# Second graph layer started ten steps earlier in a fused two-layer graph and expert kernel

## Chip, cores and metric

One NeuronCore of a Trainium2 chip runs the whole kernel in one launch. The metric is the device time of one execution in microseconds; the median of three runs before the change is 906.31 us (906.22 to 906.37). Engine names: PE is the tensor engine, DVE the vector engine, ACT the scalar engine, POOL GpSimd, SP the engine that issues most DMAs.

## The reference

`x` is (8, 1024, 128): eight graphs of 1024 nodes, held as T = 64 tiles of 128 rows, 8 tiles a graph. Four residual layers follow each other. The third, the second graph layer, is what the change touches:

```python
x = x + L0_gnn(layernorm(x), adj)     # adjacency matmul, 128->512, RMS norm, SiLU, 512->128
x = x + L0_ffn(layernorm(x))          # 8 experts, top 2 of each row, gathered into tiles of 512 rows
x = x + L1_gnn(layernorm(x), adj):
    xn = (x - mu) * rsqrt(var + eps) * gamma + beta
    A_norm = s_out[:, :, None] * adj * s_in[:, None, :]
    neighbor = (I - A_norm) @ xn
    pre = xn @ W_self + neighbor @ W_neigh
    return softplus(pre)
x = x + L1_ffn(layernorm(x))          # per tile one of 16 experts: 128->256, two 256->256 layers, 256->128
```

## The kernel before, in words

The five engines each run their own list of instructions, written out by hand, and meet at semaphores. The order of the lists comes from pipelines of numbered steps: at a step, each stage works on the tile that is its lag behind. `tile(k)` in the code is the tile whose lag is k, or nothing. There are four pipelines.

- Stage A, the first graph layer and the routing of the experts, over 64 tiles.
- Stage B, the expert steps, over NT = 46 tiles of 512 sorted rows, 49 steps with their lags (LAG_B = 3). In each step PE transposes a tile (L781), multiplies it by one expert's first weights (L793) and, three steps later, its second (L809). ACT applies Gelu (L821) and casts (L826). DVE copies the transposes (L833), takes the low half of the hidden values (L837) and adds the bias on the way out (L846). SP loads rows, loads weights and stores the output rows.
- Stage C, the second graph layer, over 64 tiles. Its parts by their lag in steps: POOL fetches the two expert results of each row with an indirect DMA, two per tile (L997, lag 0; before every eighth tile it copies the graph's row numbers, L993, into one of two sets of places, and for that it waits until the graph two before has been combined). The front, from lag FRONT on, works on a graph in eight steps: DVE adds the weighted expert results to x for half a graph (L1062, parts 0 and 2), takes statistics (L1071, L1076, parts 1 and 3), POOL makes the reciprocal root (L981, L983, part 3), DVE normalises in two passes (L1084 and L1091, parts 4 and 5), ACT scales by s_in (L1125, part 6), and PE transposes the normalised tiles (L1196) for ACT to copy (L1117). From lag MAIN on PE aggregates: per step two of the eight 128-row blocks of a half graph against 512 columns (L1170), into one PSUM bank. After four steps a half is done, DVE scales it by s_out (L1038, lag MAIN + 4) and frees the bank. PE then multiplies by the two weights (L1186, L1187, lag MAIN + 5), ACT computes the logarithm of the softplus in three functions, with two table loads (L1135, L1137, L1141, lags MAIN + 9 and + 10), DVE adds (L1043, L1048, lags MAIN + 11 and + 12).
- Stage D, the last expert layer, over 64 tiles, from step D_START = MAIN + 13 of C on. DVE takes statistics (L1211, L1222) and normalises (L1226), POOL makes the reciprocal root (L1235, L1237), PE transposes (L1279) and multiplies (L1262, L1272, L1285), ACT copies and applies Relu (L1244, L1253), DVE adds the shared weights to the routed ones (L1218) and the result to x (L1207).

Stages C and B are merged at their seam. The first MAIN steps of C (0 to MAIN - 1) are emitted inside the last MAIN expert steps, on DVE, ACT and PE each behind the expert step's own instructions: C_START = 49 - MAIN is the expert step in which C's step 0 is emitted. The steps from MAIN on run in `merged`, one loop for C and D. In it PE emits D before C, DVE the parts of C behind MAIN, then D, then the front, and ACT the front, then D, then the softplus. POOL has its own list without the expert steps: in each step first D's root, then the front's root if it is due, then the step's two gathers. SP loads the adjacency of graph 0 during the expert steps, and that of graph 1 when all expert outputs are stored, as its place in memory holds the expert steps' tiles until then.

C's and D's transposes share one PSUM bank (7). `c_transposes_before` and `d_transposes_until` count how many transposes of the other kind stand ahead, so that each waits for the copies of the other.

The lags and what follows from them stand together:

```python
FRONT, MAIN = TB, 2 * TB          # TB = 8
LAG_C = MAIN + 12
D_START = LAG_C + 1
LAST = D_START + T + LAG_D
C_START = NT + LAG_B - C_BEGUN    # C_BEGUN = MAIN
```

Of the kernel before, what the change touches and what calls it, by code (L numbers as in the profile page):

```python
# [33 lines left out]
B, N, D = 8, 1024, 128  # L34
T = B * N // P
TB = N // P
# [52 lines left out]
def is_tile(t, n):  # L89

    return t is not None and t.n == n


def at_least(eng, sem, n):

    if n > 0:
        eng.wait_ge(sem, n)
# [13 lines left out]
def build(nc, inp, out):  # L111
    with ExitStack() as ctx:
# [3 lines left out]
        def sem(name):  # L116
            return ctx.enter_context(nc.semaphore(name))
# [160 lines left out]
        d_zt = sem("d_zt")  # L278
# [599 lines left out]
        zTD = wc([2, D])  # L878
        wr = wc([WRR, L1, HB * HE])

        FRONT, MAIN = TB, 2 * TB
        C_AGG, C_TR, C_O0, C_O1 = 0, 7, 2, 3
        D_TR, D_O, D_H = 7, 1, (4, 5, 6)
        LAG_C = MAIN + 12
# [18 lines left out]
        def b_is_over(eng, q):  # L903
            for k in range(YO):
                eng.wait_ge(b_store[q][k], 16 * len([t for t in range(N0S[q], N0S[q] + NTS[q]) if t % YO == k]))

        def halves_of(graphs):

            return 2 * graphs

        def c_transposes_before(step):

            return len([g for g in range(B) for h in range(2) if FRONT + g * TB + 6 + h < step])

        def d_transposes_until(step):

            return min(max(step - D_START - 2 + 1, 0), T)

        def slot_of(g):

            return 1 - g % 2
# [102 lines left out]

        def emit_c_dve(tile):
            V, dve = nc.vector, nc.vector
            if is_tile(tile(1), 0):
                dve.wait_ge(c_st, 1)
                V.tensor_copy(srow[0:T], ps[0:T, C_TR, 0:P]).then_inc(c_stc, 1)
            if (t := tile(MAIN + 4)) and t.n % HALF == 0:  # L1030
                half = t.n // HALF
                h = half % 2
                if t.n == 0:
                    b_is_over(dve, 1)
                dve.wait_ge(c_agg, half + 1)
                dve.wait_ge(c_sb[t.g % 2], 16 * (t.g // 2 + 1))
                at_least(dve, c_pre, t.n - TB + HALF)
                V.tensor_tensor(aggTs[:, h], ps[:, C_AGG], sB[:, t.g % 2, h * HALF * D:(h + 1) * HALF * D], ALU.mult).then_inc(c_scale, 1)  # L1038
            if (t := tile(MAIN + 11)) and t.n % HALF == 0:
                half = t.n // HALF  # L1040
                h = half % 2
                dve.wait_ge(c_ln, half + 1)
                V.scalar_tensor_tensor(soft[:, h], ps[:, C_O0 + h], 0.0, soft[:, h], ALU.max, ALU.add).then_inc(c_sp, 1)  # L1043
            if (t := tile(MAIN + 12)) and t.n % HALF == 0:
                half = t.n // HALF
                dve.wait_ge(c_sp, half + 1)
                xg = x[:, t.n:t.n + HALF, :].rearrange("p t d -> p (t d)")
                V.tensor_tensor(xg, xg, soft[:, half % 2], ALU.add).then_inc(c_x, 1)  # L1048
# [46 lines left out]
        def emit_begun_dve(tile):  # L1095
            emit_c_dve(tile)
            emit_front_dve(tile)
# [12 lines left out]

        def emit_front_act(tile):
            S, act = nc.scalar, nc.scalar
            if (t := tile(FRONT + 1)) and t.n % TB >= 6:
                h = t.n % TB - 6
                act.wait_ge(c_tr, halves_of(t.g) + h + 1)
                at_least(act, c_pre, (t.g - 1) * TB)
                S.copy(xnT[:, t.g % 2, h * HALF * D:(h + 1) * HALF * D], ps[:, C_TR]).then_inc(c_tc, 1)  # L1117
            if (t := tile(FRONT)) and t.n % TB == 6:
                par, n0 = t.g % 2, t.n - 6
                act.wait_ge(c_xn, t.g + 1)  # L1120
                at_least(act, c_agg, halves_of(t.g - 1))
                if t.g == 0:
                    act.wait_ge(c_factors, 1)
                for k in range(TB):
                    ins = S.activation(xsC[:, par, k], xnC[:, k], ACT.Copy, scale=s_in[:, n0 + k:n0 + k + 1])  # L1125
                ins.then_inc(c_xs, 1)
# [24 lines left out]

        def emit_c_pe(tile):
            M, pe = nc.tensor, nc.tensor
            if is_tile(tile(0), 0):
                pe.wait_ge(c_factors, 1)
                pe.wait_ge(r_pad, PH)
                M.transpose(ps[0:T, C_TR, 0:P], s_out_neg[:], ident[:]).then_inc(c_st, 1)
            if t := tile(MAIN):
                par, i = t.g % 2, t.n % TB
                h, j = i // HALF, i % HALF  # L1160
                half = halves_of(t.g) + h
                if t.n == 0:
                    pe.wait_ge(b_zt, NT)
                if j == 0:
                    pe.wait_ge(c_xs, t.g + 1)
                    pe.wait_ge(c_adj[slot_of(t.g)][h], (t.g // 2 + 1) * (HALF * 16))
                    at_least(pe, c_scale, half)
                agg = ps[:, C_AGG].rearrange("p (i q) -> p i q", i=HALF)
                for m in (2 * j, 2 * j + 1):
                    mm = M.matmul(agg, xsC[:, par, m], adjT[:, slot_of(t.g), h * HALF:(h + 1) * HALF, m * P:(m + 1) * P],  # L1170
                                  start=(m == 0), stop=(m == TB - 1))
                if j == HALF - 1:
                    mm.then_inc(c_agg, 1)
            if t := tile(MAIN + 5):
                par, i = t.g % 2, t.n % TB
                h, j = i // HALF, i % HALF
                half = halves_of(t.g) + h
                if t.n == 0:
                    pe.wait_ge(b_f32, NT)
                    pe.wait_ge(c_tc, 2)  # L1180
                if j == 0:
                    pe.wait_ge(c_scale, half + 1)
                    at_least(pe, c_sp, half - 1)
                    pe.wait_ge(c_tc, halves_of(t.g) + 2)
                o = ps[:, C_O0 + h, j * D:(j + 1) * D]
                M.matmul(o, xnT[:, par, i * P:(i + 1) * P], wsn[:, 0], start=True, stop=False)  # L1186
                M.matmul(o, aggTs[:, h, j * P:(j + 1) * P], wsn[:, 1], start=False, stop=True).then_inc(c_pre, 1)  # L1187
            if (t := tile(FRONT)) and t.n % TB >= 6:
                h = t.n % TB - 6
                pe.wait_ge(c_xn, t.g + 1)  # L1190
                if t.g == 0 and h == 0:
                    pe.wait_ge(c_stc, 1)
                at_least(pe, c_tc, halves_of(t.g) + h)
                at_least(pe, d_zt, d_transposes_until(t.n + FRONT))
                for k in range(HALF):
                    mm = M.transpose(ps[:, C_TR, k * P:(k + 1) * P], xnC[:, h * HALF + k], ident[:])  # L1196
                mm.then_inc(c_tr, 1)
# [452 lines left out]
```

## Time and profile before

| | |
|---|---|
| median of 3 runs | 906.31 us |
| the profiled execution | 902.83 us |
| its span, first to last instruction | 900.9 us |
| PE busy | 794.9 us (88% of the span) |
| DVE busy | 637.4 us (71%) |
| ACT busy | 559.0 us (62%) |
| POOL busy | 510.3 us (57%) |
| mean granted clock of PE | 0.975 of full speed |
| POOL's gathers, 128 | 148.9 us busy, 1163 ns each |

The profiled execution is 3.48 us below the median of the runs. Busy shares are averages over stages with different limits; the page cuts the span into 40 slices of 22.5 us and gives each engine's busy share in tenths:

```profile
PE   1999988999889997887999857699999999999987
...
DVE  4558888878888776885777955686767676645653
ACT  1647775777567776655668522457676666666674
POOL 1324787888678777584057087787666674211220
```

### The profile page before, as it was taken

The page shows a single profiled execution, that of the slowest core. Times are in us where ns is not written, and L with a number is a line of the kernel's source. Part 1 is how long each engine was busy: PE and PEld are TensorE (multiplying, and loading weights), DVE is VectorE, ACT ScalarE, POOL GpSimd, SP SyncE. Part 2 cuts the span into 40 slices and gives each one's busy share as a digit, 9 for nine tenths or more (in the row PEclk, how much of TensorE's full clock was granted, in tenths as well). Part 3 has the DMA queues.
Part 4 walks back from the last instruction along what each step waited for, and adds up shares of the span by engine and source line. Part 5 has one row for each costly group of instructions (what it writes and reads, how often), then busy time and mean ns, then how long its engine had stood idle before and what let it go on. Part 6 is the DMA issues. An engine that isn't in the chain of part 4 may idle for free.

```text
span 900.9 us, 22491 instructions
## 1 busy us (share of the span) xinstructions
PE 794.9 (88%) x6665; PEld 653.0 (72%) x6665; DVE 637.4 (71%) x2253; ACT 559.0 (62%) x1232; POOL 510.3 (57%) x696
## 2 busy tenths in 40 slices
PE   1999988999889997887999857699999999999987
PEld 1788877888778885665777533477778787778886
DVE  4558888878888776885777955686767676645653
ACT  1647775777567776655668522457676666666674
POOL 1324787888678777584057087787666674211220
PEclk9889999999999999999999997999999999999999
DMA  9740615143236205687888767876777776534454
GB/s 370 295 188 2 254 51 211 43 200 139 103 141 206 77 31 161 203 260 233 253 233 235 217 203 252 278 245 221 262 237 244 244 263 232 170 97 133 120 171 132
DMA packets 107322, 171.40 MB, mean 190 GB/s; under 512 B 10788, under 2 KB 73828, under 8 KB 105668
## 3 DMA queue, kind: packets, MB, share of 16 engines
q1 hardware_dynamic: 99012, 153.18, 50.7%
q0 software_dynamic: 8192, 16.79, 5.8%
q8 instruction: 56, 0.92, 0.4%
q14 instruction: 62, 0.51, 0.2%
HBM read 134.51 MB, written 29.39 MB: 182 GB/s over the span
## 4 chain that ended last, share of the span: by engine, by line
PE 52%; POOL 12%; DVE 12%; issue 9%; ACT 6%; DMA 5%; SPq 2%; ACTq 1%; DVEq 0%; POOLq 0%
PE ps L1272 10%; PE ps L1170 8%; PE ps L1560 6%; PE ps L793 5%; PE ps L809 5%; POOL expert_rows L535 4%; PE ps L1582 3%; PE ps L1570 2%; PE ps L1262 2%; PE ps L1285 2%; POOL work L997 2%; PE ps L781 2%; ACT tables L1253 2%; DMA x<-in_x 2%; PE ps L1576 1%
## 5 line engine op out<-in xcount | busy, mean ns | idle before, releaser
L997 POOL DMA_INDIRECT work<-expert_out,work x128 | 148.9, 1163 | 40.6 <-issue 32.0
L535 POOL DMA_INDIRECT expert_rows<-work x128 | 135.1, 1055 | 42.1 <-issue 28.9
L1560 PE MATMUL ps<-work,adjT 128*128 128x129 f32 x1024 | 133.5, 285 | 13.2 <-DVE work L1368 13.2
L1170 PE MATMUL ps<-adjT,work 128*128 128x512 f32 x256 | 125.3, 615 | 14.9 <-DVE work L1038 14.9
L1272 PE MATMUL ps<-tables,espace 128*128 128x128 f32 x1024 | 132.8, 276 | 2.2 <-ACT tables L1253 1.2
L1560 PEld LDWEIGHTS ps<-work,adjT 128*128 128x128 f32 x1024 | 124.6, 198 | 13.2 <-issue 13.2
L1272 PEld LDWEIGHTS ps<-tables,espace 128*128 128x128 f32 x1024 | 124.3, 192 | 3.1 <-issue 1.8
L1253 ACT ACTIVATE tables<-ps,btab 128x128 f32<-128x128 f32 x256 | 79.6, 366 | 21.8 <-issue 12.2
L821 ACT ACTIVATE adjT<-ps,eb 128x512 f32<-128x512 f32 x92 | 58.3, 684 | 53.0 <-PE ps L793 51.4
L1235 POOL TENSOR_SCALAR work<-work 128x1 f32<-128x1 f32 x64 | 21.8, 341 | 120.7 <-DVE espace L1226 66.2
L1218 DVE TENSOR_TENSOR espace<-espace,ws 128x512 f32<-128x512 f32 x128 | 81.9, 680 | 9.2 <-DMA espace<-in_wr 9.2
L1170 PEld LDWEIGHTS ps<-adjT,work 128*128 128x128 f32 x256 | 45.1, 195 | 50.7 <-issue 50.2
L809 PEld LDWEIGHTS ps<-work,adjT 128*128 128x128 f16 x1104 | 65.7, 98 | 15.3 <-issue 3.4
L1505 ACT ACTIVATE work<-work 128x512 f32<-128x512 f32 x64 | 40.4, 632 | 57.7 <-DVE work L1420 57.5
L793 PE MATMUL ps<-adjT,espace 128*128 128x512 f16 x276 | 68.6, 386 | 7.4 <-issue 6.0
L809 PE MATMUL ps<-work,adjT 128*128 128x128 f16 x1104 | 69.6, 220 | 3.8 <-issue 2.5
L1582 PE MATMUL ps<-w,work 128*128 128x128 f32 x512 | 70.3, 282 | 1.6 <-DVE x L1429 1.6
L1570 PE MATMUL ps<-w,work 128*128 128x512 f16 x192 | 53.3, 386 | 20.8 <-DVE work L1420 20.3
L1513 ACT ACTIVATE work<-adjT 128x1024 bf16<-128x1024 f32 x64 | 66.8, 1044 | 0.0
L1582 PEld LDWEIGHTS ps<-w,work 128*128 128x128 f32 x512 | 64.7, 198 | 1.7 <-issue 1.7
L1436 DVE SCALAR_TENSOR_TENSOR work<-work,epsx,ps 128x128 f32<-128x128 f32 (+1 forms) x128 | 38.6, 343 | 37.4 <-PE ps L1560 37.2
L1244 ACT COPY espace<-ps 128x128 f32<-128x128 f32 x64 | 16.8, 263 | 75.8 <-PE ps L1279 75.7
(192 smaller groups left out, 1755.6 us busy)
## 6 DMA issues: line engine op xcount, KB each, us to landing
adjT<-in_adjT SPq DMA_DIRECT2D x65, 512.0 KB, 5.1
espace<-in_wr SPq DMA_DIRECT2D x64, 512.0 KB, 4.3
adjT<-in_adjT SPq DMA_DIRECT2D x7, 4096.0 KB, 14.6
adjT<-expert_rows SPq DMA_DIRECT2D x46, 256.0 KB, 3.0
expert_out<-work SPq DMA_DIRECT2D x46, 256.0 KB, 3.5
work<-espace SPq DMA_DIRECT2D x46, 128.0 KB
expert_rows<-work SPq DMA_DIRECT2D x18, 256.0 KB, 3.3
espace<-s_out_rows SPq DMA_DIRECT2D x8, 512.0 KB, 5.6
```

The costliest lines, as they stand in the source:

```text
L535: G.indirect_dma_start(xs_rows, bass.IndirectOffsetOnAxis(slot[:, ring, k, i:i + 1], 0), zhl[:, ring, i, :], None).then_inc(r_scat[phase(t ...
L793: mm = M.matmul(ps[:, 1 + 2 * (t.n % 2) + c, 0:TS], ew1[:, bass.ds(e * 2 + w, 1), c * P:(c + 1) * P].rearrange("p a b -> p (a b)"), zTb[:, ...
L809: mm = M.matmul(ps[:, 5 + t.n % 2, s * D:(s + 1) * D], hhl[:, t.n % 3, a, c * TS + s * P:c * TS + (s + 1) * P], w2t[:, t.n % W2R, k * D:(k ...
L997: G.indirect_dma_start(yg[:, par, i, k, :], None, y_rows[q], bass.IndirectOffsetOnAxis(places[:, par, i, k:k + 1], 0)).then_inc(c_gath[par ...
L1170: mm = M.matmul(agg, xsC[:, par, m], adjT[:, slot_of(t.g), h * HALF:(h + 1) * HALF, m * P:(m + 1) * P], start=(m == 0), stop=(m == TB - 1))
L1218: V.tensor_tensor(w, w, ws[:, l * HB:(l + 1) * HB], ALU.add).then_inc(d_weff[l], 1)
L1253: ins = S.activation(hD[l][:, t.s % 2, c * P:(c + 1) * P], ps[:, D_H[l], c * P:(c + 1) * P], ACT.Relu, bias=bias)
L1272: mm = M.matmul(ps[:, D_H[l + 1], c * P:(c + 1) * P], wr[:, t.n % WRR, l, k * HE + c * P:k * HE + (c + 1) * P], hD[l][:, t.s % 2, k * P:(k ...
L1513: S.activation(junk_n.rearrange("p (a b) -> p a b", b=P), adjT[:, p, :, i * P:(i + 1) * P], ACT.Identity, accum_out=dout[:, t.n:t.n + 1]). ...
L1560: mm = M.matmul(ps[:, t.s % 2, 0:D + 1], adjT[:, p, i, m * P:(m + 1) * P], xn[:, p * TB + m, :], start=(m == 0), stop=(m == TB - 1))
L1570: M.matmul(bank, aggT[:, t.s % 2, a], w1[:, w], start=(n == 0), stop=False)
L1582: M.matmul(ps[:, 6, 0:D], sT[:, t.s % 2, c * P:(c + 1) * P], w2[:, c, :], start=(c == 0), stop=False)
```

## The change

FRONT goes from 8 to 12 and MAIN from 16 to 26. So the last 26 expert steps carry steps of C instead of 16, and C_START goes from 33 to 23. A new constant TURN = FRONT + 4 = 16 is the lag base of the xn transposes on PE and their copies on ACT, which had FRONT. Ahead of the first aggregation there are now the fronts of graphs 0 (steps 12 to 18) and 1 (steps 20 to 26, the last part, on ACT, in the first merged step); before it was graph 0's alone (8 to 14), with graph 1's in steps 16 to 22, beside the aggregation of graph 0. The s_out transpose and its copy go from steps 0 and 1 to 10 and 11, and stay in the same expert steps. The calls that prepare stage C on DVE and ACT are tied to C_START and come ten expert steps earlier. D_START goes from 29 to 39. No instruction is added or removed.

```diff
-        FRONT, MAIN = TB, 2 * TB
+        FRONT, MAIN = TB + 4, 3 * TB + 2
+        TURN = FRONT + 4
...
-            return len([g for g in range(B) for h in range(2) if FRONT + g * TB + 6 + h < step])
+            return len([g for g in range(B) for h in range(2) if TURN + g * TB + 6 + h < step])
...
-            if is_tile(tile(1), 0):
+            if is_tile(tile(11), 0):
                 dve.wait_ge(c_st, 1)
...
-            if (t := tile(FRONT + 1)) and t.n % TB >= 6:
+            if (t := tile(TURN + 1)) and t.n % TB >= 6:
                 h = t.n % TB - 6
                 act.wait_ge(c_tr, halves_of(t.g) + h + 1)
...
-            if is_tile(tile(0), 0):
+            if is_tile(tile(10), 0):
                 pe.wait_ge(c_factors, 1)
...
-            if (t := tile(FRONT)) and t.n % TB >= 6:
+            if (t := tile(TURN)) and t.n % TB >= 6:
                 h = t.n % TB - 6
                 pe.wait_ge(c_xn, t.g + 1)
...
-                at_least(pe, d_zt, d_transposes_until(t.n + FRONT))
+                at_least(pe, d_zt, d_transposes_until(t.n + TURN))
```

## Rows read from the trace of the kernel before

**Rows 1.** The page: the chain that ended last, shares by engine.

```profile
PE 52%; POOL 12%; DVE 12%; issue 9%; ACT 6%; DMA 5%; SPq 2%; ACTq 1%; DVEq 0%; POOLq 0%
```

**Rows 2.** By stage: start:end, length, busy per engine, clock, DMA share, GB/s.

```profile
457.00:494.00 37.00, 36.10 (x430) 27.52 (x428) 27.69 (x36) 28.92 (x38) 29.15 (x23) 1.00 0.81 235
...
517.00:528.00 11.00, 6.96 (x90) 5.48 (x88) 9.84 (x24) 6.64 (x14) 10.12 (x4) 1.00 0.29 82
528.00:546.00 18.00, 7.29 (x20) 3.12 (x18) 7.71 (x34) 0.59 (x1) 12.80 (x15) 0.80 0.92 322
...
593.00:850.00 257.00, 249.12 (x1697) 203.44 (x1696) 170.68 (x555) 170.05 (x461) 132.40 (x176) 1.00 0.63 206
```

**Rows 3.** Waits from 480 to 600 us: total us, times, longest.

```profile
POOL work L981 <- DVE work L1076: 25.9, 3, 23.3
```

**Rows 4.** Order of time, DVE: start us, us, work [idle before <-releaser].

```profile
541.80 2.31 DVE L1062 SCALAR_TENSOR_TENSOR x<-work,gw,x 128x128 f32<-128x128 f32 x8 [9.64 <-DMA work<-expert_out,work]
```

**Rows 5.** Chain in order of time, 500 to 600 us: start, us.

```profile
523.26 3.40 POOL work L997
```

**Rows 6.** Order of time, POOL, beside the expert steps.

```profile
458.76 1.95 POOL L997 DMA_INDIRECT work<-expert_out,work  x1 [0.31 <-issue]
461.02 0.95 POOL L997 DMA_INDIRECT work<-expert_out,work  x1 [0.30 <-issue]
...
516.67 0.21 POOL L981 TENSOR_SCALAR work<-work 128x8 f32<-128x8 f32 x1 [23.28 <-DVE work L1076]
...
519.90 3.05 POOL L997 DMA_INDIRECT work<-expert_out,work  x1 [0.19 <-issue]
```

**Rows 7.** Order of time, PE: aggregation and the first transpose L1279.

```profile
528.26 7.03 PE L1170 MATMUL ps<-adjT,work 128*128 128x512 f32 x16
546.44 6.63 PE L1170 MATMUL ps<-adjT,work 128*128 128x512 f32 x8 [11.14 <-DVE work L1038]
...
571.32 1.95 PE L1170 MATMUL ps<-adjT,work 128*128 128x512 f32 x4 [3.72 <-DVE work L1038]
...
581.55 0.30 PE L1279 MATMUL ps<-ident,espace 128*128 128x128 f32 x1 [3.07 <-ACT work L1117]
...
585.36 1.94 PE L1170 MATMUL ps<-adjT,work 128*128 128x512 f32 x4
```

**Rows 8.** Order of time, DVE, expert steps with graph 0's front.

```profile
458.66 1.23 DVE L837 TENSOR_TENSOR adjT<-adjT 128x1024 f16<-128x1024 f32 x1 [0.20 <-issue]
...
501.47 2.31 DVE L1062 SCALAR_TENSOR_TENSOR x<-work,gw,x 128x128 f32<-128x128 f32 x8
...
506.03 0.86 DVE L1071 BATCH_NORM_STATS2 work<-x 128x6 f32<-128x128 f32 x4
...
518.69 2.18 DVE L1084 SCALAR_TENSOR_TENSOR work<-x,work,lng 128x128 f32<-128x128 f32 x8
...
522.52 2.18 DVE L1091 SCALAR_TENSOR_TENSOR work<-work,lng 128x128 f32<-128x128 f32 x8
```

**Rows 9.** Order of time, POOL, from 546 us to the expert layer's tiles.

```profile
546.14 1.67 POOL L983 TENSOR_TENSOR work<-work,mhalf 128x8 f32<-128x8 f32 x1
548.00 1.08 POOL L997 DMA_INDIRECT work<-expert_out,work  x1 [0.19 <-issue]
...
561.43 0.98 POOL L997 DMA_INDIRECT work<-expert_out,work  x1 [0.79 <-POOL work L993]
...
578.65 0.25 POOL L1235 TENSOR_SCALAR work<-work 128x1 f32<-128x1 f32 x1
...
582.11 0.26 POOL L1235 TENSOR_SCALAR work<-work 128x1 f32<-128x1 f32 x1
```

**Rows 10.** Waits of PE from 593 to 850 us: total, times, longest.

```profile
PE ps L1279 <- ACT work L1117: 6.3, 5, 1.6
```

**Rows 11.** Order of time, ACT, the step of the xn transposes.

```profile
655.37 2.43 ACT L1125 ACTIVATE work<-work,s_in 128x128 f32<-128x128 f32 x8
...
659.51 1.28 ACT L1141 ACT_TABLE_LOAD   x1
```

## The prediction, made before the change was run

> **What bounds the kernel now.** I read the page first (40 slices, chain by engine), then the table by stage, the waits between 480 and 600 us, the chain in order of time there, and last the order of single instructions on each engine. The page gives PE 52% of the chain, POOL 12% and DVE 12% [rows 1]. The table by stage tells where: from 593 to 850 us PE is busy 249.12 of 257 us, but from 517 to 528 it loses 4.0 and from 528 to 546 us 10.7 us, and POOL is busy 12.80 of 18.00 in that second piece [rows 2]. That is the seam between the expert steps and the second graph layer, the place of the change. The order of time on PE shows two holes, 11.14 and 3.72 us, released by DVE's scaling L1038 [rows 7]. That is queued behind the combination L1062 of graph 1, which waited 9.64 us for gathers [rows 4]. The chain in order of time runs over POOL there, gathers L997 one after another [rows 5]. POOL is late because at its step 11 it sat 23.28 us waiting for the statistics of graph 0 [rows 6]; its three such waits come to 25.9 us [rows 3]. The holes are what the change can win: 14.9 us, plus the half clock: eight matmuls took 6.63 us behind the hole where sixteen took 7.03 us before it [rows 7], so 3.1 us more (the mean granted clock of that stage was 0.80, against 1.00 in the stages around it [rows 2]: 1.2 GHz just after PE had idled, 2.4 GHz before and later).
>
> **Steps.** C step s is numbered as in the code; m = s - MAIN counts from the first aggregation, so that the two kernels can be laid over each other. The number of m steps is the same. Against m, moved earlier are: combine, statistics and normalisation (s = 12.. instead of 8.., so 6 steps earlier in m), transposes of xn (2 steps), and POOL's gathers (10 steps). Against the expert steps, PE's s_out transpose stays where it is; the preparation of DVE moves ten expert steps forward (494 to about 461 us), where its inputs are there, at no cost, and so does the Exp of ACT with its two table loads.
>
> **1. What goes.** Graph 1 is combined and normalised before m = 0, so L1038 at m = 4 is no longer behind a gather that has just been issued. Both holes and the half clock go [rows 7]. So does 3.07 us ahead of the first layer-step transpose L1279 [rows 7], as the xn transposes of graph 2 come two steps earlier.
>
> **2. What the expert steps get.** A front is 2.31 x 2 (combine), 0.86 x 2 (statistics), 2.18 + 2.18 us [rows 8], with the short aggregations of the statistics some 11.4 us of DVE per graph, on an engine already busy 27.69 of 37 us there [rows 2], that is 2.6 us (L846, L833, L837) of each step of 3.3 us (eleven steps in 37 us). Two fronts instead of one lie there now. Graph 0's combination, at 501.47 us [rows 8] in expert step 41, moves six steps back to about 482; the xn of graph 0 (L1091) is reached after five steps of 2.6 and 9.2 us of front, at 504. There it waits for POOL's power, 509.2 by the sum below, and is done at 511.4. Steps 41 to 46 follow with 3.3, 3.3, 4.9, 3.9, 4.9 and 3.2 us (base or 2.6 plus the front's part; the last has no tile to split): 534.9. One L837 and one step's L809 (1.5 us) later PE begins m = 0, at about 538 instead of 528.26 us [rows 7]. By itself this costs the end nothing if something else is later at m = 16; it is.
>
> **3. POOL's queue, the term that decides.** POOL runs gathers and the power of the normalisation in one order. Its first work for the expert layer's tiles (L1235, s = D_START) stood behind 29 tiles of gathers; now it stands behind 39. It gains the 23.28 us of waiting and pays 20 gathers. Worked out from 493.4 us, the end of its eleventh tile [rows 6], which doesn't move: 56 gathers of 1.26 us each (0.95 and 0.30 or 0.31 of issue [rows 6]) are 70.6 us; three powers for graphs 0 to 2, 1.67 us and with L981 and the gaps about 2.2 us each [rows 9], 6.6 us; three copies of places, 0.20 us and 0.79 of waiting for it [rows 9], 3.0 us; and gathers that meet DVE's L837 take 1.95 us instead of 0.95 [rows 6, 8], about 0.85 us more on average, and once in each of the some ten expert steps left: 8.5 us. Sum 88.7, so L1235 starts at 582.1 instead of 578.65 [rows 9]. The same sum for the kernel before, from 516.67 (36 gathers 45.4, three powers 6.6 and 1.1 for the one beside L837, two copies 2.0, 4.5 for the stretched gathers of 3.05 and 3.40 us, 2.6 of the other waits [rows 3, 5, 6]), gives 578.9 for 578.65.
>
> Then a new neighbour: with FRONT = 12 the power for graph 3 falls into POOL's step 39, which is now D_START. In the kernel before no such power lay between the first tiles. L1235 of the second tile starts 1.1 + 2.2 + 2.6 + about 0.1 us after the first, at 588.1, before 582.11 [rows 9]. DVE has behind its wait for that (L1226, z of tile 1) the eight L1091 of graph 3 (2.18 us) and behind these L1038: 588.9, 589.4, 591.6, 592.3. So the aggregation at m = 16 starts at about 592.7; before it was 585.36 [rows 7]. From there on PE is the bound in both: before, it was idle 7.9 of 257 us behind 593 us [rows 2]. Term: +7.3 us. The gains of part 1 are all inside it: they lie before m = 16 and are absorbed by POOL. Bounds: if no gather meets L837 the term is -1.2; if each of the 24 gathers up to the end of the experts does, at 1.00 us each, it is +22.8. I take +7.3 because the sum of rows gives the kernel before to 0.2 us.
>
> A rule of the Trainium skill bears here (SBUF — State Buffer, "Who interferes with whom"): a DVE instruction with two SBUF inputs holds a port pair against a GpSimd instruction that reads SBUF, and the later one blocks fully. The stretched gathers beside L837 (two SBUF inputs) agree. By that rule L1062, L1084 and L1091 would stretch gathers too, which is the last rival below.
>
> **4. Behind m = 16.** In 593 to 850 us PE waits only for ACT's L1117, 6.3 us in five pieces [rows 10]: in the step of the xn transposes ACT also has L1125 (2.43 us) and the table load (1.28 us) and Ln of L1141, and the copy comes after them [rows 10, 11]. In m mod 8, L1125 moves from 6 to 0, the copies from 7 and 0 to 5 and 6. One copy now stands behind Abs, table load and Exp instead, about 0.3 us late by the order of time. On DVE, L1091 now stands with L1043 in m mod 8 = 7 and right ahead of the scaling: L1043 starts late (it waits for ACT's Ln), then 0.6 + 1.9 + 0.7 of waiting for POOL + 2.1 us, and the d additions of the next step come up to 0.7 us after L1285 wants its bank. So per graph 1.26 us goes and 0.3 to 1.0 comes: -1.3 to -4.8 over five graphs; I take -3.0, the middle.
>
> **Costed at nothing.** SP: its loads of graph 1's adjacency are issued after the last expert store, some 3 us behind the first aggregation, so at 541 us, and graph 1 is wanted at 564 us (POOL's power for graph 2 at 560.8, L1091, L1038). Cover gone, each us late would count one for one. The wait of POOL for the expert outputs at tile 32 falls at 564 us, also 20 us after.  Buffers of xn and xs are now reused 1 step after they are free (before 7 for xs), still behind.
>
> **Sum.** Against the profiled execution (902.83 us, span 900.9): +7.3 - 3.0 = +4.3, so 907.1. The median of the runs, 906.31, is 3.5 us above the profiled one; the same difference on it gives 910.6 us.
>
> **Rivals.**
> (a) Faster: POOL isn't late, because the queue ahead of the experts' tiles gets through where I have it stretched. Then PE decides: 538.3 + 7.0 for the first half, three halves of 8.6, three scalings of 1.3, 1.8 of transposes (four times 0.45) is 576.8; with the first L1262 and L1279 and their waits some 580 us for m = 16 instead of 585.36, so -5.4, and -3.0 behind it: 897.9 us. For it: POOL was idle 23 us, and PE's holes do go. Against: 20 gathers at their fastest are 25.2 us, more than the idle time. It decides where m = 16 starts before 585.4, i.e. POOL gains 7 us on my sum. With half of that the time is 902 to 904.
> (b) The terms cancel: fewer stretched gathers (5 instead of 10, -4) and -3 to -5 behind m = 16: within 1.8 us of 906.3.
> (c) Slower than forecast: the second front lengthens the expert steps so much that the statistics of graph 1 come after POOL asks for them. DVE has them at 534.9 us (part 2); POOL is there after 24 gathers, a power, a copy and nine stretches, 30.2 + 2.2 + 1.0 + 7.7 from 493.4, at 534.5, so there is no slack; every us DVE is later is a us of the end. With 4 to 6 us more: 914 to 917 us.
> (d) DVE's front itself blocks POOL: 4 x 2.31 + 4 x 2.18 = 18 us, all beside gathers now: about 928 us. Against it: beside L1084 and L1091 of graph 1 a gather took 1.08 us [rows 9]. This is what the Trainium skill's page named above would give.
>
> **Chances.** Forecast 0.42, (c) 0.16, (d) 0.05, together slower by over 0.2% 0.63; (b) 0.15; (a) with its halves 0.22. 0.2%, 1.8 us, is about what a measurement of this kernel tells from no change. Range: 900 to 917 leaves out some 0.1 below (the whole of (a)) and 0.1 above ((d), the worst of (c)).
>
> **What will show it.** Right: POOL's wait of 23 us shrinks below 5; no PE wait of over 3 us on L1038 before m = 8; the first L1235 at 580 to 586 us; L1170 at m = 16 at 590 to 595 us; the chain there runs over POOL L997; the five waits for L1117 shrink to under 2 us in all. Wrong if L1235's first start is before 577 us or PE holes between 545 and 590 are under 5 us in all (then (a)), or if L1117's waits stay.

## The result, and the profile after

The changed kernel takes 901.99 us (median of ten runs, 900.1 to 905.2), the kernel before beside it 907.04 us (ten runs, 904.86 to 910.96): ratio 0.9949, 95% interval 0.9932 to 0.9966. It is 5 us faster, where the forecast was 910.6 us, slower; the time lies inside the range, near its lower edge. The profiled execution took 900.10 us with a span of 898.2 us, before 902.83 and 900.9 us.

The page after, engines in 40 slices and the chain that ended last by engine. Each slice is 22.5 us. The seam lies in the 23rd to 26th: in the 23rd POOL's 0 of before has become a 7, and PE's 5 has moved from the 24th to the 25th:

```profile
PE   1899998999889996888989875899999999999987
...
DVE  4558888878888776896678994568777675445653
...
POOL 1324787888768778486057777777676322111220
PEclk9888999999999999999999997989999999999999
...
PE 55%; POOL 14%; DVE 12%; issue 9%; DMA 4%; SPq 3%; ACT 2%; DVEq 1%; ACTq 0%; POOLq 0%
```

The table by stage after, columns as in [rows 2]:

```profile
457.00:494.00 37.00, 33.69 (x413) 25.94 (x410) 31.60 (x65) 25.42 (x33) 28.04 (x28) 1.00 0.87 241
...
517.00:528.00 11.00, 8.15 (x98) 6.29 (x95) 10.68 (x32) 6.11 (x9) 7.61 (x8) 1.00 0.53 146
528.00:547.00 19.00, 17.15 (x73) 9.17 (x74) 15.44 (x60) 3.62 (x10) 14.87 (x15) 1.00 0.77 273
547.00:557.00 10.00, 0.59 (x5) 0.40 (x3) 2.74 (x9) 0.47 (x2) 8.12 (x10) 0.64 0.88 329
...
593.00:850.00 257.00, 255.11 (x1748) 209.30 (x1747) 165.88 (x528) 172.13 (x462) 106.73 (x155) 1.00 0.60 202
```

Against [rows 2], DVE's first stage rises from 27.69 to 31.60 us and PE loses 2.4 us there. (The windows stand at the same times in both, and the first gather starts 0.65 us later in the kernel after.) From 528 to 547 us PE now works, and its hole has moved to 547 to 557 us. The last row holds the gain: 255.11 us busy of 257, before 249.12.

The waits from 480 to 600 us after (total us, times, longest):

```profile
PE ps L1171 <- DVE work L1039: 14.0, 4, 9.7
...
DVE work L1092 <- POOL work L984: 8.7, 1, 8.7
...
PE ps L1280 <- DVE espace L1227: 2.5, 1, 2.5
...
POOL work L982 <- DVE work L1077: 1.3, 1, 1.3
```

POOL's 25.9 us [rows 3] have become 1.3. (Behind line 881 every line of the kernel after is one higher than before: L1171 is L1170, and so on. turn_later and lead8 below have the same numbers; xs_later has those of before; in pool_plus10 the lines that are shown are three higher than before, and four in hole_only, lead8_roots, lead6_roots and no_low_half.) Yet PE waits as long as before: 14.0 us for the scaling, where the two holes of [rows 7] were 14.9. The order of time on PE after, where [rows 7] stand before:

```profile
529.75 7.09 PE L1171 MATMUL ps<-adjT,work 128*128 128x512 f32 x16
538.27 1.96 PE L1171 MATMUL ps<-adjT,work 128*128 128x512 f32 x4 [1.43 <-DVE work L1039]
...
557.25 3.75 PE L1171 MATMUL ps<-adjT,work 128*128 128x512 f32 x4 [9.66 <-DVE work L1039]
...
582.41 0.33 PE L1280 MATMUL ps<-ident,espace 128*128 128x128 f32 x1 [2.50 <-DVE espace L1227]
585.21 3.75 PE L1171 MATMUL ps<-adjT,work 128*128 128x512 f32 x4 [2.46 <-DVE work L1039]
...
591.58 1.88 PE L1171 MATMUL ps<-adjT,work 128*128 128x512 f32 x4
```

On DVE and POOL the hole at m = 8 (557.25) reads so:

```profile
554.26 2.24 DVE L1092 SCALAR_TENSOR_TENSOR work<-work,lng 128x128 f32<-128x128 f32 x8 [8.66 <-POOL work L984]
556.42 0.68 DVE L1039 TENSOR_TENSOR work<-ps,espace 128x512 f32<-128x512 f32 x1
```

```profile
551.18 0.94 POOL L998 DMA_INDIRECT work<-expert_out,work  x1 [0.30 <-issue]
552.19 0.20 POOL L982 TENSOR_SCALAR work<-work 128x8 f32<-128x8 f32 x1
552.48 1.67 POOL L984 TENSOR_TENSOR work<-work,mhalf 128x8 f32<-128x8 f32 x1
...
575.42 0.25 POOL L1236 TENSOR_SCALAR work<-work 128x1 f32<-128x1 f32 x1
...
576.69 1.78 POOL L984 TENSOR_TENSOR work<-work,mhalf 128x8 f32<-128x8 f32 x1
...
581.09 0.23 POOL L1236 TENSOR_SCALAR work<-work 128x1 f32<-128x1 f32 x1
```

The scaling L1039 stands behind the normalisation L1092 of graph 2, that waits for graph 2's power, and this stands in POOL's list behind two gathers a tile, one every 1.25 us without a pause. The front no longer waits for a gather but for a root, with the same effect.

To see where the 5 us come from I cut each execution at two points of the order of time: the start of the first gather, and the start of the aggregation at m = 18, from which PE is the bound. Us; the root column is the start of the first L1235:

| kernel | first gather | 22 gathers take | first root | m = 18 | first gather to m = 18 | m = 18 to the end |
|---|---|---|---|---|---|---|
| before | 457.36 | 36.0 | 578.65 | 593.54 | 136.2 | 307.4 |
| before, second trace | 459.53 | 34.3 | 580.65 | 599.08 | 139.6 | 307.5 |
| before, third trace | 458.10 | 32.5 | 581.41 | 597.63 | 139.5 | 307.7 |
| after | 458.01 | 31.5 | 575.42 | 596.08 | 138.1 | 302.1 |
| after, second trace | 458.97 | 32.0 | 577.18 | 597.51 | 138.5 | 302.2 |

The seam takes 138.4 us before (mean of three, 3.4 us apart) and 138.3 us after. The part behind it takes 307.5 us before and 302.2 us after. So the gain of 5 us lies behind m = 18, and the seam gives none, as far as three and two traces that differ by up to 3.4 us can tell.

Inside the seam two things cancel. The aggregation at m = 16 starts 128.0, 131.4 and 131.4 us behind the first gather before, and 127.2 and 128.0 us after: 2.6 us earlier in the mean. From m = 16 to m = 18 the kernel before takes 8.2 us in all three traces, the kernel after 10.87 and 10.54 us, as its matmuls run at half clock behind m = 16 for a while (3.75 us for four at 585.21, granted clock 0.50).

### The profile page after: what moved, and what is told of

Same layout as the page of the kernel before. It is cut to its first block, busy times and chain, and to the rows that moved or that the text cites. A ratio compares the mean times of both kernels' runs of the same rounds, so it can differ in the third digit from the quotient of the medians.

```text
span 898.2 us, 22491 instructions
## 1 busy us (share of the span) xinstructions
PE 795.1 (89%) x6665; PEld 653.4 (73%) x6665; DVE 636.8 (71%) x2253; ACT 558.7 (62%) x1232; POOL 502.2 (56%) x696
## 4 chain that ended last, share of the span: by engine, by line
PE 55%; POOL 14%; DVE 12%; issue 9%; DMA 4%; SPq 3%; ACT 2%; DVEq 1%; ACTq 0%; POOLq 0%
PE ps L1273 11%; PE ps L1171 9%; PE ps L1561 6%; POOL expert_rows L535 4%; POOL work L998 4%; PE ps L793 4%; PE ps L809 3%; PE ps L1583 3%; PE ps L1263 3%; PE ps L1286 3%; PE ps L1571 3%; DMA x<-in_x 2%; PE ps L1577 1%; PE ps L781 1%; POOL work L1482 1%
## 5 line engine op out<-in xcount | busy, mean ns | idle before, releaser
L998 POOL DMA_INDIRECT work<-expert_out,work x128 | 137.2, 1072 | 41.5 <-issue 34.4
L1171 PE MATMUL ps<-adjT,work 128*128 128x512 f32 x256 | 127.1, 622 | 14.0 <-DVE work L1039 14.0
L1236 POOL TENSOR_SCALAR work<-work 128x1 f32<-128x1 f32 x64 | 16.8, 263 | 151.3 <-DVE work L1223 101.6
L1254 ACT ACTIVATE tables<-ps,btab 128x128 f32<-128x128 f32 x256 | 79.2, 365 | 21.5 <-issue 13.3
L1171 PEld LDWEIGHTS ps<-adjT,work 128*128 128x128 f32 x256 | 45.4, 197 | 49.4 <-issue 48.9
L1044 DVE SCALAR_TENSOR_TENSOR work<-ps,work 128x512 f32<-128x512 f32 x16 | 11.1, 691 | 70.6 <-ACT work L1142 70.6
## 6 DMA issues: line engine op xcount, KB each, us to landing
work<-espace SPq DMA_DIRECT2D x46, 128.0 KB, 3.0
```

Source lines behind the costliest of these rows:

```text
L998: G.indirect_dma_start(yg[:, par, i, k, :], None, y_rows[q], bass.IndirectOffsetOnAxis(places[:, par, i, k:k + 1], 0)).then_inc(c_gath[par ...
L1254: ins = S.activation(hD[l][:, t.s % 2, c * P:(c + 1) * P], ps[:, D_H[l], c * P:(c + 1) * P], ACT.Relu, bias=bias)
```

## The experiments

Ratios are to the kernel before run beside each.

**again_before, again_after, third_before.** Both kernels once more and the kernel before a third time, one run each, no edit: 908.52, 901.63 and 907.20 us, spans 906.6, 899.7 and 905.3 us.

> The kernel before, unchanged, for a second trace. In the first one POOL's 22 gathers up to its wait took 36.0 us, in the changed kernel and three others 30.4 to 31.8 us. Theory: how many gathers meet L837 is a matter of where the two rows of instructions happen to fall, so it differs from run to run: 31 to 34 us here. Rival: it belongs to this kernel's schedule: 35.5 to 36.5 us again.

> The changed kernel, unchanged, for a second trace. Theory: POOL's 22 gathers take 30 to 34 us, and whatever they take, the first root of the expert layer's tiles comes 83 to 88 us behind their end, and the aggregation at m = 16 9.5 to 10 us behind that root (9.79 in the first trace). Rival: m = 16 doesn't follow that root: the distance differs by over 1 us.

> The kernel before once more, for a third trace of its seam. Its 22 gathers took 36.0 and 34.3 us, and from the first gather to the aggregation at m = 18 it was 136.2 and 139.6 us. Theory: this distance varies by some 3 us between runs, so the third lies between 135 and 141; in the changed kernel it was 138.1 and 138.5, so the seam gives nothing or little. Rival: over 141 us, and the first trace was an exception that hid a gain in the seam.

They are the other rows of the table above. The second trace of before, 34.3 us, lies between its two expectations; in the second of after m = 16 stands 9.79 us behind the first root, as in the first. The 22 gathers beside the expert steps take 32.5 to 36.0 us in the same kernel, so the trace on which the prediction rests had the slowest gathers of the three in this stretch, and at the same time the shortest seam. It also escaped a half clock that the other two show. There the second hole was 5.21 and 4.27 us instead of 3.72 [rows 7], and the four matmuls behind it took 3.75 and 3.63 us instead of 1.95. The second trace reads:

```profile
573.33 3.75 PE L1170 MATMUL ps<-adjT,work 128*128 128x512 f32 x4 [5.21 <-DVE work L1038]
```

Behind m = 18 all traces of a kernel agree within 0.3 us.

**turn_later.** The kernel before with the transposes of xn and their copies one step later (the two counts of transposes follow, as in the change).

```diff
+        TURN = FRONT + 1
...
-            if (t := tile(FRONT + 1)) and t.n % TB >= 6:
+            if (t := tile(TURN + 1)) and t.n % TB >= 6:
...
-            if (t := tile(FRONT)) and t.n % TB >= 6:
+            if (t := tile(TURN)) and t.n % TB >= 6:
```

> The kernel before with one edit: PE's xn transposes and ACT's copies of them one step later (lag base 9 instead of 8), so that the copy no longer follows ACT's scaling by s_in, table load and Ln in one step. If the gain of the change behind 593 us is this collision, the waits of PE for the copy (6.3 us in five pieces) go here too, and the ratio to before is 0.993 to 0.995, with the seam (first aggregation to m = 16) as before. If the gain came with the earlier front instead, the waits stay or turn into others of the same length, and the ratio is 0.998 to 1.002.

904.17 us, ratio 0.9971 (0.9947 to 0.9994), between the two ratios expected. Waits of PE from 593 to 850 us:

```profile
PE ps L1286 <- DVE x L1208: 5.2, 5, 1.2
```

The five waits for the copy L1117 are gone, as they nearly are in the kernel after (one of 0.3 us is left), but the same stretch still takes 307.0 us. Five waits for DVE's L1207 of up to 1.2 us have come in their place. The reason stands in the order of time on DVE: L1043, ahead of L1207, waits for ACT's logarithm.

```profile
663.92 0.69 DVE L1044 SCALAR_TENSOR_TENSOR work<-ps,work 128x512 f32<-128x512 f32 x1 [5.62 <-ACT work L1142]
664.53 0.28 DVE L1208 TENSOR_TENSOR x<-x,ps 128x128 f32<-128x128 f32 x1
```

So the copy alone was not the cause. What is late is the logarithm L1141, and both the copy on ACT and the additions on DVE come behind it.

**xs_later.** The kernel before with nothing but ACT's scaling by s_in (L1125, 2.43 us [rows 11]) one step later, out of the step that holds the logarithm.

```diff
-            if (t := tile(FRONT)) and t.n % TB == 6:
+            if (t := tile(FRONT + 1)) and t.n % TB == 6:
```

> The kernel before with one edit: ACT's scaling by s_in (L1125) one step later, so that it no longer shares a step with table load and Ln. In turn_later the waits for the copy went but 5.2 us of waits of L1285 for DVE's L1207 came, behind the same late Ln. Theory: the late Ln is the common cause, so both kinds of wait are under 1.5 us in all in 593 to 850 us, and that stretch is 4.5 to 6 us shorter; ratio to before 0.993 to 0.996. Rival: the steady part gains from DVE's lumps lying elsewhere, and waits of 4 us or more stay here under one name or another: 0.998 to 1.001.

896.81 us, ratio 0.9882 (0.9853 to 0.9912): more than twice the gain of the whole change from one line, and more than I had expected. The order of time on ACT, at the place of [rows 11]:

```profile
658.98 1.28 ACT L1141 ACT_TABLE_LOAD   x1
660.27 0.63 ACT L1141 ACTIVATE work<-work 128x512 f32<-128x512 f32 x1
660.80 0.57 ACT L1117 COPY work<-ps 128x512 f32<-128x512 f32 x1
661.27 2.45 ACT L1125 ACTIVATE work<-work,s_in 128x128 f32<-128x128 f32 x8
```

The scaling now comes behind the logarithm and the copy. The waits of PE from 593 to 850 us, first of xs_later and then of the kernel after:

```profile
PE ps L1285 <- DVE x L1207: 1.2, 1, 1.2
```

```profile
PE ps L1286 <- DVE x L1208: 1.2, 1, 1.2
...
PE ps L1280 <- ACT work L1118: 0.3, 1, 0.3
```

The time from the first xn transpose of one graph to that of the next, mean of the last four, in order before, turn_later, after, xs_later: 42.99, 42.84, 41.70 and 41.38 us. The stretch behind m = 18 takes 299.9 us in xs_later, 7.6 less than before. The change took L1125 out of the logarithm's step too, as FRONT went by four steps and not by ten as MAIN did. That this is what the change wins behind m = 18 is concluded from xs_later and turn_later; the kernel after with L1125 put back into that step was not run. Where the remaining 0.3 us a graph between after and xs_later lie, I did not follow up.

**pool_plus10.** The kernel after with one useless POOL instruction ahead of step 33's gathers; it took 10.57 us.

```diff
+                if step == 33:
+                    G.tensor_tensor(smask[:], mhalf[:], mhalf[:], ALU.pow)
```

> The changed kernel with one more power on POOL (128x64, about 10.6 us by the row of the same form in stage C's factors) ahead of the gathers of tile 33; nothing reads it. Theory: POOL's queue sets the seam, so the first L1236-like root of the expert layer's tiles and the aggregation at m = 16 come 10 us later, and the kernel is 8 to 11 us slower than the changed one (ratio to before 1.004 to 1.008). Rival: after the change PE or ACT sets the seam and POOL has room: under 3 us slower than the changed one (ratio 0.995 to 0.998).

914.06 us, ratio 1.0084 (1.0061 to 1.0108), 12.1 us above the 901.99 of the kernel after, just above the 8 to 11 us expected. The first root comes 129.6 us behind the first gather, against 117.8 in the kernel after (mean of its two traces), and m = 18 comes 150.5 us behind it against 138.3: 11.8 and 12.2 us for 10.57. POOL sets the seam and has no slack. Where m = 16 stands follows that root: 9.78 to 9.80 us behind it in both traces of the kernel after and in pool_plus10, hole_only, lead8, lead8_roots and no_low_half. On PE most of the delay shows as a longer wait for D's normalisation, which hangs on POOL's root; in the kernel after it is 2.5 us:

```profile
PE ps L1282 <- DVE espace L1229: 11.3, 2, 10.7
```

**hole_only.** The kernel after with graph 2's root four steps earlier in POOL's list (27 instead of 31), and the roots of graphs 0 and 1 where they are. It aims at the hole of 9.66 us alone.

```diff
+            ROOT_AT = [15, 23, 27] + [FRONT + g * TB + 3 for g in range(3, B)]
...
-                if (t := tile(FRONT)) and t.s % TB == 3:
-                    pool.wait_ge(c_stats, t.g + 1)
+                if step in ROOT_AT:
+                    g = ROOT_AT.index(step)
+                    pool.wait_ge(c_stats, g + 1)
```

> The changed kernel with one edit: POOL makes the front's root of graph 2 four steps earlier in its list (27 instead of 31), which takes away the largest hole of PE in the seam (9.66 us before m = 8). Theory: POOL's total queue ahead of the second root of the expert layer's tiles sets m = 16, and the hole only moves there: m = 16 stays 9.5 to 10 us behind the first such root, which starts as before, and the ratio to before stays within 0.003 of the changed kernel's 0.995. Rival: the largest hole is what costs: m = 16 comes 8 to 10 us earlier, ratio 0.984 to 0.987.

901.38 us, ratio 0.9929 (0.9903 to 0.9955), whose interval overlaps that of the change. The waits from 480 to 600 us:

```profile
DVE espace L1230 <- POOL work L1241: 15.8, 5, 9.9
PE ps L1283 <- DVE espace L1230: 11.1, 2, 10.2
PE ps L1174 <- DVE work L1042: 6.1, 4, 2.5
```

PE's waits for the scaling fall from 14.0 to 6.1 us, and 10.2 us of waiting appear ahead of the first transpose of the expert layer (581.53 us), which needs POOL's root. The aggregation at m = 16 stays 9.78 us behind the first root. PE's hole in the seam is a symptom: filled at one place it opens again where POOL's next result is due.

**lead8 and lead8_roots.** If POOL's list is the bound, what stands ahead of its first root for the expert layer counts. lead8 is the kernel after with four steps less of lead, so eight gathers less ahead of that root (1.25 us each, 10 us); the s_out transpose and its copy stay in their expert steps by going four steps back too. lead8_roots also places the roots of graphs 0 and 1 four steps later, where their statistics are ready.

```diff
-        FRONT, MAIN = TB + 4, 3 * TB + 2
+        FRONT, MAIN = 8, 22
```

```diff
+            ROOT_AT = [15, 23] + [FRONT + g * TB + 3 for g in range(2, B)]
```

> The changed kernel with FRONT = 8 and MAIN = 22: the front and the aggregation stay at the same expert steps and at the same distance (14 steps) as in the changed kernel, only POOL's gathers run four tiles less ahead (35 instead of 39 tiles before the first root of the expert layer's tiles). If each tile of gathers ahead costs 2.5 us of the end, as in the prediction's sum, this is 10 us faster than the changed kernel: ratio to before 0.984. Rival: POOL is paced by the statistics of graph 1 at about 527 us and has eight tiles between two fronts in either kernel, so it only waits longer there and nothing is won: 0.994 to 0.996.

> As lead8, but POOL makes the front's reciprocal root of graphs 0 and 1 four steps later in its own list (15 and 23, as in the changed kernel), so that it goes on with gathers instead of waiting for statistics. If POOL's queue sets the seam, the first root of the expert layer's tiles starts at about 566 us instead of 575, the aggregation at m = 16 at about 576 instead of 585, the 9.7 us hole of PE before m = 8 goes, and the ratio to before is 0.983 to 0.987. If something else is right behind POOL (PE's own work ends at about 577 to 580), 0.988 to 0.991. If POOL is not the bound: 0.994 to 0.996.

lead8: 900.04 us, ratio 0.9927 (0.9897 to 0.9957). lead8_roots: 891.45 us (889.1 to 893.14), ratio 0.9826 (0.979 to 0.9862), the best of all. The first lies by its rival, with nothing won at the seam, the second by its first expectation; both are a little below the ratios given. POOL's wait for the statistics from 480 to 600 us, first in lead8, then in lead8_roots with PE's waits:

```profile
POOL work L982 <- DVE work L1077: 10.9, 3, 9.5
```

```profile
PE ps L1174 <- DVE work L1042: 6.1, 4, 2.5
...
PE ps L1283 <- DVE espace L1230: 2.7, 1, 2.7
...
POOL work L985 <- DVE work L1080: 2.6, 1, 2.6
```

In lead8 the 10 us of gathers saved came back as 10.9 us of waiting: its seam takes 138.5 us, as before and after. With the roots moved it takes 127.9 us, 10.4 less, and the part behind m = 18 302.7 us, as in the kernel after. So in POOL's list a wait costs as much as gathers of the same length; only with both gone does the seam get shorter. The hole at m = 8 is gone as well, as the root of graph 2 now stands eight gathers nearer to the front of the list (544.25 us, behind it m = 8 at 550.46).

**lead6_roots.** Two steps of lead less again, with the roots at 15, 23 and 27.

> As lead8_roots with FRONT = 6 and MAIN = 20: two tiles of gathers less before the first root of the expert layer's tiles (33 instead of 35). If POOL's queue is still alone the bound, that root and m = 16 come 5 us earlier and the ratio to before is 0.976 to 0.979. Rival: DVE's statistics of the first expert layer's tile (565.9 us there, 0.9 us ahead of POOL) are right behind, so POOL waits for them and at most 1 us is won: 0.981 to 0.984.

894.01 us, ratio 0.9863 (0.9838 to 0.9888), slower than either expectation; seam 130.6 us. Now POOL waits at the expert layer's root for DVE's statistics, and four gathers less no longer help:

```profile
POOL work L1239 <- DVE work L1226: 4.4, 1, 4.4
```

The first root stands 109.5 us behind the first gather, in lead8_roots 108.5, and from m = 16 to m = 18 it is 10.87 us instead of 9.57. With 0.4 us more from the root to m = 16 these make up the 2.7 us by which the seam is longer.

**no_low_half.** What stretches gathers? The kernel after without L837 from expert tile 27 on, so that the low half of the hidden values is left out there.

```diff
+                if t.n < 27:
                     V.tensor_tensor(hhl[:, t.n % 3, 1], hT[:, t.n % 2].rearrange("p c q -> p (c q)"), hhl[:, t.n % 3, 0], ALU.subtract).then_inc(b_lo, 1)
+                else:
+                    V.engine_nop().then_inc(b_lo, 1)
```

> The changed kernel, with DVE's L837 left out from expert tile 27 on (the low half of the hidden values isn't made there, so these experts' outputs are less exact). Theory: L837 is what stretches POOL's gathers beside the expert steps, so the 22 gathers take 22 x 1.26 + 2 = 29.5 to 30.5 us and none before 530 us is over 1.2 us; the root of graph 1 no longer waits, and the first root of the expert layer's tiles comes 3 to 5 us earlier against the first gather (117.4 and 118.2 us before). Rival: the stretches are from something else (the bias L846, the copy L833, traffic): 31 us and more, stretches stay.

897.32 us in one run, span 895.4. POOL in order of time, gathers where the kernel after has some of 1.3 to 1.9 us:

```profile
489.17 0.94 POOL L1001 DMA_INDIRECT work<-expert_out,work  x1 [0.30 <-issue]
...
526.01 0.20 POOL L985 TENSOR_SCALAR work<-work 128x8 f32<-128x8 f32 x1 [6.53 <-DVE work L1080]
```

From 461.00 to 518.53 us no gather exceeds 1.07 us. So L837 is what stretches nearly all of them beside the expert steps. It is not the only one that can: later in the same run, where L837 is left out, a gather took 1.99 us beside the combination of graph 2 (L1066, which is L1062). The kernel after has the same, the gather first and then DVE's combination beside it:

```profile
532.97 1.99 POOL L1001 DMA_INDIRECT work<-expert_out,work  x1 [0.34 <-issue]
```

```profile
533.77 1.85 POOL L998 DMA_INDIRECT work<-expert_out,work  x1 [0.79 <-POOL work L994]
```

```profile
533.63 2.31 DVE L1063 SCALAR_TENSOR_TENSOR x<-work,gw,x 128x128 f32<-128x128 f32 x8
```

The 22 gathers took 29.1 us instead of 31.5 and 32.0. But the first root came only 1.7 us earlier, less than expected, counted from the first gather (116.1 against 117.8). POOL then waited 6.5 us for the statistics of graph 1. Right behind a faster POOL stands DVE's front, as rival (c) had it.

## Why the prediction was wrong

**The sum** had +7.3 us at the seam and -3.0 behind it. Measured were 0 and -5.3. The step that failed is part 3, "POOL's queue, the term that decides": both what it charged the kernel after and what it held against it. Part 4 was mis-sized by 2.3 us.

**Part 3, the anchor.** The sum started "from 493.4 us, the end of its eleventh tile, which doesn't move". In the kernel after the 22nd gather ended at 489.5 us. The three traces of before show 36.0, 34.3 and 32.5 us for these 22 gathers, the two of after 31.5 and 32.0. I had taken the slowest of three draws for a fixed point: 3.9 us. That the same sum gave the kernel before to 0.2 us was no support, since it began at 516.67 us, behind the stretch in question.

**Part 3, the sum behind it.** From there to the first root the prediction had 88.7 us; measured are 85.9 and 86.2 in the two traces. The 8.5 us for stretched gathers were 4.6 and 4.9 us, the excess of the 56 gathers over 0.95 us each. In the first trace, L837 alone stretched three of them noticeably (at 493.61, 511.63 and 517.28 us, 1.6 us together), not ten at 0.85; another 1.8 us came from two gathers that stood mainly beside the front's own passes (504.13, L1092, with 0.3 us of L837; 533.77, L1063), which the sum had at nothing. On the other side POOL waited 1.3 us for the statistics of graph 1, which the sum did not have; the rest of it came out to 0.2 us. The size of the stretch had been taken from rows of the trace that had most of it. The root came at 575.42 instead of 582.1 us.

**Part 3, from the root to m = 16.** I had 10.6 us, measured 9.79, and that the root of graph 3 would fall between the first two of the expert layer was right: L984 at 576.69, and the second L1236 at 581.09, 5.67 us behind the first where I had 6.0. So m = 16 stood at 585.21 and not at 592.7, which is 7.5 us from anchor, sum and this step together. Not in my sum was the half clock behind it: the four matmuls at 585.21 took 3.75 us where four took 1.94 before [rows 7], and from m = 16 to m = 18 went 10.87 us instead of 8.18.

**Part 3, what it was compared with.** The prediction set 592.7 against the 585.36 of one trace of before. There m = 16 stood 6.71 us behind the first root, in the other two traces 10.25 and 8.04, with the half clock that the first had escaped. Behind the first gather m = 18 stood at 136.2 us, where the mean of three is 138.4. So even a right forecast of this point (138.1) would have given a loss of 2 us that is none. Against the mean, m = 16 moved by -2.6 us, which is below the lower bound of the term, -1.2: that bound took the anchor as fixed.

**Parts 1 and 3 together** were right in their mechanism, that PE's holes are absorbed by POOL. The 25.9 us of POOL's waits went down to 1.3, and 20 gathers (25 us at 1.25) took their place; the chain from 550 to 600 us runs for 39.4% over L998. The sum of the seam came to nothing where I had it at a loss. pool_plus10 (10.57 us put in, 12.2 us later) and lead8_roots (10 us taken out, 10.4 earlier) show that POOL's list decides it.

**Part 1** failed in one point besides. "Both holes and the half clock go" held for the old places only: in their stead came 9.66 us at m = 8, with 3.75 us for four matmuls behind it. The holes were "absorbed", but I had not said where. And the 3.07 us ahead of L1279 did not go: 2.50 us are left, now for DVE's L1226, which hangs on POOL's root.

**Part 2** gave m = 0 at 538 us, measured 529.75, and the statistics of graph 1 at 534.9, measured 527.1. The xn of graph 0 came at 502.99 as worked out (504), but didn't wait for POOL's power, which started at 500.89. As POOL was earlier by as much, the slack of rival (c) was 0 as I had it: POOL waited 1.28 us.

**Part 4** had the waits for L1117 shrink, 6.3 to under 2 us: 0.3. It charged up to 1.0 us a graph for a late L1043 on DVE, which didn't come, and had the wrong reason. That its 1.26 us a graph for the copy agrees with the measured 1.29 (42.99 to 41.70) is chance: turn_later, which moves the copy alone, gains nothing behind m = 18 (307.0 against 307.5 us). xs_later, which moves L1125 alone, gains 7.6. So what the change wins is, by these two runs, that 2.43 us of ACT's work no longer stand in the logarithm's step; both the copy and DVE's additions hung on the logarithm.

**The rivals.** The time lies at the "half of (a)", 902 to 904, and m = 16 at 585.21 just meets (a)'s mark of 585.4, but not by its mechanism: POOL still decides, not PE. The result is nearest to (b): its -4 for fewer stretched gathers is what was measured (8.5 to 4.6), the seam came to nothing, and the gain behind it was larger. (d) fell as it was priced. It had 18 us of blocking by the front alone, and all stretches of the 56 gathers together were 4.6 us. Beside L1063 of graph 1 (513.64 us on DVE) the gather at 513.50 took 0.95 us, and that at 531.75 beside L1092 too. But others were stretched: that at 533.77 beside L1063 of graph 2 took 1.85 us. The trace of before had shown it too, with its 3.05 and 3.40 us beside L1084 and L1091 of graph 0 [rows 6, 8], where L837 takes 1.2 us; the 1.08 us that the prediction held against (d) is one draw. The Trainium skill (SBUF — State Buffer, "Who interferes with whom") has a DVE instruction with two SBUF inputs contend with a GpSimd instruction that reads SBUF. That agrees with L837, beside which gathers of up to 1.63 us stood in this stretch and without which none exceeded 1.07, and with the row at 533.77. At 513.50 and 531.75 no stretch is seen, so a front's pass beside a gather did not always cost its length here; what decides it is open.

**The signs I had named.** POOL's wait below 5 us: yes. No PE wait over 3 us for L1038 before m = 8: yes, but one of 9.66 us at m = 8. First root at 580 to 586: no, below the 577 that I had set as the mark against me. m = 16 at 590 to 595: no. The chain over L997: yes. L1117 under 2 us: yes.

## What to carry to other kernels

Where an engine's list sets the end of a stage, a wait in it and work moved ahead of it cost about the same: the change traded 24.6 us of POOL's waiting for 25 us of gathers and gained nothing at the seam, while fewer gathers ahead together with roots asked for only when ready gained 10. When waits for one producer vanish and the period stays, look for the instruction ahead of that producer that a second consumer also waits for: moving 2.43 us of ACT work out of the step that holds it gave 1.2%. And take the anchor of a sum from several traces, or carry their spread (here 3.5 us) into the range; the same holds for the time that the sum is compared with.

The version to use of those run is lead8_roots, 891.45 us, ratio 0.9826 (0.979 to 0.9862). With after's behaviour behind m = 18 (302.7 against 299.9 us in xs_later) there may be, as an estimate from these two, some 2.8 us more in it; that combination wasn't tried.

## What was unexpected in the hardware

A pause of PE can cost more than its length. Behind the hole of 9.66 us four matmuls took 3.75 us at a granted clock of 0.50 instead of 1.88, and two holes of 2.50 and 2.46 us, with one transpose of 0.33 us between them, were followed by the same 3.75 at 585.21, though PE had been busy 19.49 of the 22 us from 560 to 582. In lead8_roots 2.72 and 2.46 us of holes at the same place were followed by 3.34. It does not always: in the first trace of before the four matmuls behind a hole of 3.72 us took 1.95 us, and behind holes of 3.07 and 0.32 us 1.94 [rows 7], at a granted clock of 1.00, though PE had been busy only 14.76 of the 21.5 us from 560 to 581.5. In the other two traces of before holes of 5.21 and 4.27 us were followed by 3.75 and 3.63. What separates these cases, the runs do not show.

The time of a gather varies with where DVE's instructions fall beside it: in three traces of one kernel the same 22 gathers took 32.5, 34.3 and 36.0 us, as L837 falls beside them or not, and the seam as a whole differed by 3.4 us, while behind it the traces agree within 0.3 us.
